# Computing the addresses of eight weight tiles together ahead of their matmuls, in the first expert layer of a mixture-of-experts kernel

## The diff under test

```diff
-                er.append(t.value_load(tb_pe[0:1, w:w + 1], min_val=0, max_val=7 * 1024))
+                er.append(t.alloc_register(f"expert{w}"))
+                t.reg_load(er[w], tb_pe[0:1, w:w + 1])
...
             def window(c, w):
                 n = c * NW + w
+
+                nc.disable_value_cache = False
+                r = t.alloc_register(f"wt{n}")
+                t.reg_add(r, er[w], (c % 4) * 8192)
+                r = t.snap(r, donate=True, min_val=0, max_val=31 * 1024)
+                wa = [ring[:, ds(r + d * 128, 128)] for d in range(ND)]
+                for a in wa:
+                    t.lower_ap(a, for_matmul_weights=True)
...
                 for d in range(ND):
-                    mm = t.matmul(ps, ring[:, ds(er[w] + ((c % 4) * 8192 + d * 128), 128)],
+                    mm = t.matmul(ps, wa[d],
                                   xw[:, w * 2048 + d * WN:w * 2048 + (d + 1) * WN].shape_from_register(sr[w]),
                                   start=(d == 0), stop=(d == ND - 1))
...
+            nc.disable_value_cache = True
             e2 = [t.value_load(tb_e2[0:1, i:i + 1], min_val=0, max_val=7 * 1024) for i in range(NT)]
```

## What the kernel has to compute

```python
xn = _layernorm(x)
router_logits = jnp.einsum('bth,eh->bte', xn, router_w)          # E = 8 experts
topk_values, topk_indices = jax.lax.top_k(router_logits, 2)
topk_weights = softmax(topk_values)
h1 = jnp.einsum('bth,efh->btef', xn, w1) + b1                    # H = 1024, F = 4096
h1 = gelu(h1)
expert_outputs = jnp.einsum('btef,ehf->bteh', h1, w2) + b2
mixed = sum over the two chosen experts of expert_outputs * topk_weights
x = x + attention(xn) + mixed                                    # x: 8 x 2048 x 1024
```

## The kernel as it stood

| | of the kernel before |
|---|---|
| time of the profiled execution | 1848.82 us |
| span of the slowest core (core 3) | 1847.0 us |
| spans of all cores | 1784.0 to 1847.0 us |
| granted TensorE clock, core 3, mean | 0.876 of full speed |
| PE busy | 1488.3 us (81% of the span) |
| weight loads (PEld) busy | 911.5 us (49%) |
| DVE / ACT / POOL busy | 881.7 / 423.3 / 143.3 us |

### One profiled run, no edit

The page is one execution under the profiler, slowest core; times in us unless marked ns, Lnnn a source line. Parts: engine busy times, 40 slices in busy tenths (PEclk is TensorE's granted clock), DMA queues, the critical chain, the costliest instruction groups (busy, mean ns, idle before and its releaser), DMA issues.

```text
span 1847.0 us, 33580 instructions; the slowest of 8 cores (1784.0 to 1847.0 us)
## 1 busy us (share of the span) xinstructions
PE 1488.3 (81%) x9458; PEld 911.5 (49%) x9481; DVE 881.7 (48%) x1623; ACT 423.3 (23%) x833; POOL 143.3 (8%) x186
## 2 busy tenths in 40 slices
PE   2549376899999999999999949999899999996000
PEld 2323165677777777777777723444343444442000
DVE  5402111322222222222222239999888999998026
ACT  6210043444444444444444410000000000000000
POOL 1340052000000000000000000000000000000140
PEclk9779687899889988999889879999999999998555
DMA  9806358666666666666666653888787888974999
GB/s 254 173 12 205 103 151 109 152 149 148 144 128 140 136 137 141 139 145 149 148 141 129 137 130 91 192 190 190 168 189 165 189 194 193 192 168 172 313 310 324
DMA packets 73420, 306.59 MB, mean 166 GB/s; under 512 B 9927, under 2 KB 35143, under 8 KB 64816
## 3 DMA queue, kind: packets, MB, share of 16 engines
q0 software_dynamic: 19408, 168.05, 47.8%
q1 hardware_dynamic: 53856, 136.39, 22.5%
HBM read 364.27 MB, written 78.68 MB: 240 GB/s over the span
## 4 chain that ended last, share of the span: by engine, by line
PE 65%; DMA 15%; DVE 6%; issue 5%; another core or an unknown queue 3%; ACT 2%; POOL 2%; SPq 1%; DVEq 1%; ACTq 0%
PE P L390 41%; PE P L426 19%; DMA hr<-h 10%; DMA big<-y,slots 3%; PE P L338 3%; DVE big L717 2%; DVE big L714 1%; DMA y<-big 1%; DMA ring<-xn,rows 1%; POOL big L796 1%; PE P L373 1%; SPq L843 1%; DMA big<-x 1%; PE P L312 1%
## 5 line engine op out<-in xcount | busy, mean ns | idle before, releaser
L390 PE MATMUL P<-big,ring 128*128 128x0 bf16 x5888 | 775.1, 262 | 14.3 <-ACT big L489 8.1
L390 PEld LDWEIGHTS P<-big,ring 128*128 x5888 | 579.4, 102 | 205.9 <-issue 19.5
L426 PE MATMUL P<-ring,hr 128*128 (+1 forms) x2496 | 561.1, 384 | 66.4 <-DMA hr<-h 28.4
L489 ACT ACTIVATE big<-P,b1w 128x256 bf16<-128x256 f32 x736 | 345.3, 474 | 444.7 <-PE P L390 399.9
L689 DVE COPY big<-big 128x256 bf16 x736 | 168.4, 229 | 562.1 <-ACT big L489 531.3
L426 PEld LDWEIGHTS P<-ring,hr 128*128 128x128 bf16 x2496 | 245.2, 99 | 381.5 <-issue 100.1
L717 DVE SCALAR_TENSOR_TENSOR big<-P,mask,big 128x1024 f32<-128x1024 f32 x333 | 421.2, 1282 | 24.6 <-PE P L426 21.2
L709 DVE SCALAR_TENSOR_TENSOR big<-P,mask,big 128x1024 f32 x77 | 98.8, 1284 | 24.9 <-DVE big L709 13.4
L373 PE MATMUL P<-hr,ring 128*128 128x128 bf16 x368 | 35.7, 257 | 55.0 <-issue 45.1
L749 POOL DMA_DIRECT2D ring<-w1r x32 | 17.1, 535 | 725.7 <-PE P L390 652.5
L725 DVE SCALAR_TENSOR_TENSOR ring<-big,wts,ring 128x1024 f32<-128x1024 f32 x16 | 20.5, 1282 | 97.7 <-DMA ring<-base 84.2
(11 more groups left out here) (131 smaller groups left out, 270.4 us busy)
## 6 DMA issues: line engine op xcount, KB each, us to landing
ring<-w1r POOLq DMA_DIRECT2D x32, 2048.0 KB, 16.4
ring<-w2r POOLq DMA_DIRECT2D x32, 2048.0 KB, 16.5
h<-big SPq DMA_DIRECT2D x96, 224.0 KB, 15.2
hr<-h SPq DMA_DIRECT2D x30, 672.0 KB, 7.6
h<-big SPq DMA_DIRECT2D x96, 192.0 KB, 14.2
hr<-h SPq DMA_DIRECT2D x30, 576.0 KB, 5.6
y<-big SPq DMA_DIRECT2D x32, 512.0 KB, 8.8
big<-x SPq DMA_DIRECT2D x16, 512.0 KB, 16.7
```

Of the source, the lines that this page charges most:

```text
L390: mm = t.matmul(ps, ring[:, ds(er[w] + ((c % 4) * 8192 + d * 128), 128)], xw[:, w * 2048 + d * WN:w * 2048 + (d + 1) * WN].shape_from_regi ...
L426: mm = t.matmul(pr[:, j * 512:(j + 1) * 512], hp[n % 2][:, h0:h0 + 128], rhs, start=(ki == 0), stop=(ki == len(ks) - 1))
L489: s.activation(hw[:, w * WN:(w + 1) * WN], bank[bank_of[n]][:, 0:WN], AF.Gelu, bias=b1w[:, c * NW + w:c * NW + w + 1]).then_inc(a_h, 1)
```

## A guess before measuring

TensorE's serial chain of address, load and matmul was taken to bound the first layer. A stretch falls from 1056 to 960 ns (800 plus 160 exposed), 70 us over 736 stretches: 1848.8 to about 1780 us, range 1720 to 1858 us.

## On the chip

New time over old: 0.8885, so faster.

The changed kernel takes 1642.95 us (median of three runs, 1635.32 to 1647.21 us) against 1855.93 us before; the ratio is 0.8885, with a 95% interval of 0.8765 to 0.9006. It is faster, by about three times as much as was forecast.

The account below looks back on a forecast made before the run.

Parts of the forecast that it names:

- Nothing but TensorE sets the pace, and it isn't the stream of columns: First layer, line 390: matmuls 132 ns apart, 1056 ns for eight; columns of a mean stretch need only about 78 ns each.
- One serial chain of address, load and matmul, of which 86 ns are left without the address: First-layer matmuls: removing the 46 ns address from 132 leaves 86 ns; eight take 688 to 896 ns, say 800.
- Some 160 ns of the bunch stay exposed: Head of each first-layer stretch: about nine register operations, 414 ns if separate, partly hidden behind earlier matmuls; 160 ns exposed.
- The price of a full stretch, 112 ns a matmul: First layer's full stretches: 256 columns take about 112 ns a matmul, 896 ns for eight.
- The sum: First layer: 960 instead of 1056 ns a stretch, 96 ns x 736 stretches = 70 us saved.
- the other stages stay: Everything outside the first layer's matmuls keeps its time, so 1848.8 - 70 gives about 1780 us.
- The way to the other side: Stretch head: register operations all exposed, starving the array; 1102 ns a stretch and more, about 34 us slower, 1885 us; slower 0.13.
- The clock: TensorE, granted 0.91: nearly a fifth of the time at 1.2 GHz, where the stream counts more; a denser stream may hold it up.

## Review

### Why the prediction was right in its direction and wrong in its size

**The main cause.** The first layer was bound by the issue of instructions by TensorE's sequencer, not by the array. Each of its 5888 matmuls had a register instruction that computed the address of its weight tile, and from one to the next 124 ns passed, whether the stretch had 256 columns (109 ns of the array) or a handful (25 ns). The change lets the compiler pack the operations of two tiles into one instruction: four for a stretch of eight matmuls instead of eight, 132 ns apart, so that the sequencer needs about 550 instead of 1041 ns. The mean stretch's stream is 685 ns; the sequencer now runs ahead and the array sets the pace. A chunk (23 stretches, 184 matmuls) fell from 24.3 to 15.8 us.

That the sequencer's time in sum does this, and not that the instructions left the space between matmuls, is shown by two more kernels, one with eight instructions bunched ahead of their stretch and one with four, three of which stand between the matmuls again. The kernel before, timed beside these two, took 1846.63 us; the changed kernel's 1642.95 us is from the first measurement, beside 1855.93 us:

| register instructions of a stretch | between the matmuls | bunched ahead of them |
|---|---|---|
| eight | 1846.63 us | 1745.32 us |
| four | 1653.65 us | 1642.95 us |

With four, the place makes no difference that the runs resolve (0.896 and 0.889 of the kernel before, the latter with an interval of 0.877 to 0.901). With eight, bunching alone is worth about half of the gain, because instructions side by side start 104 ns apart instead of 124; but the sum stays above the stream, and a chunk takes 21 us.

**"Nothing but TensorE sets the pace, and it isn't the stream of columns": right.** The forecast took it from 132 ns between matmuls at a mean of 178 columns. It might have gone further: three short stretches in a row took 132 ns for a matmul like the mean of the chunk, though the array can do such a matmul in 25 ns, so the pace hardly depended on columns.

**"One serial chain of address, load and matmul, of which 86 ns are left without the address": wrong, and the step that failed.** It took 46 ns, the duration of the register instruction, as its price, and ascribed the rest of the 132 to load and matmul. By the starts, the register instruction accounts for 95 of 124 ns (from its start to that of the load behind it) and the pair for 29; in a bunch, with no pair between, it takes 104. With the addresses ready ahead of time, short stretches run at 25 ns a matmul, 200 ns a stretch; the sum had 688 ns for them. And the step credited the place: it took the time as saved because the address left the space between the matmuls, where the four instructions cost no more than ahead of them (1653.65 against 1642.95 us). The duration that the profile gives a register instruction isn't the time that the sequencer needs for it.

**"Some 160 ns of the bunch stay exposed": wrong, some 20 do.** In a run of full stretches the next bundle of addresses starts at 352.32 us while the loads that follow from 352.41 us on belong to a stretch whose addresses are already there; the first matmul that this bundle can serve starts at 353.39 us, 1.07 us later. The Trainium skill, page "TensorE: Matmul & The Clock Gate", section "Part 2: What happens when you issue a matmul", says that the sequencer takes the next instruction as soon as one is committed to the engine; the trace agrees, with that lead of 1.07 us. The lead is used up where a chunk ends in short stretches: once a chunk the array then stands for 0.4 to 0.6 us until the next addresses are there (from 363.48 to 363.88 us, for one), which is about 20 ns for each of 23 stretches.

**The price of a full stretch, 112 ns a matmul: right.** Measured are 109 ns. The same page of the Trainium skill, section "Back-to-back issue gap", gives N/2.4 + 2.5 ns at 2.4 GHz for a matmul without its load, by which an estimate for 256 columns is 109.2 ns, and about 25 ns for very few; the trace agrees with both (109 and 25 ns), though here each matmul has a load. For pairs of load and matmul the section gives 131 ns at 512 columns; the trace doesn't agree, as the second layer's pairs of 512 columns start most often 216 ns apart.

**The sum.** The forecast had 960 ns for a stretch, 70 us in all. Undisturbed it is 685 ns, and at 15.8 us each the chunks alone would be worth 31 x (24.3 - 15.8) = 264 us. The first layer gained 199.5 us. The difference is what the forecast left out altogether, with "the other stages stay" and no term for the DMA engines: a faster first layer asks for its weights in less time. The share of the DMA engines rose from 0.64 to 1.02, stores of `h`, the first layer's result, that had landed within 15.8 us took up to 45.2 us, and as only two staging buffers take turns for them, VectorE waited for a free one, ScalarE for VectorE and the matmuls for ScalarE, 61.4 us in all; on the slowest core such chunks took 24 to 31 us. With the weight loads cut to an eighth from the fifth chunk on the kernel took 1585.78 us and these long chunks were gone.

**The way to the other side,** a bunch of register instructions that starves the array (1885 us in the forecast), would have needed more sequencer time than before. Eight unpacked in a bunch came to about 910 ns for a stretch, less than the 1041 ns of before, so even then the kernel was faster, by 101 us.

**The clock** had little part in it. In the kernel before it fell to 1.2 GHz around the start of each chunk, behind the short stretches at the end of the one before (0.50 of full speed from 807.2 to 809.8 us, for one), and full stretches took 1.6 to 1.7 us there; but the sequencer got ahead in that time, and the next stretches ran at 109 and 25 ns a matmul until the lead was used up. The chunk stayed at the sequencer's sum, 23.9 of 24.3 us, whatever the clock: the chunks from 490.4 and 514.6 us, in windows with a mean granted clock of 0.84, took 24.2 and 24.4 us, and the one from 466.1 us, with 0.93, took 24.3 us. The windows (length, busy us of PE, PEld, DVE, ACT and POOL, granted clock, DMA share, GB/s):

```profile
466.00:490.00 24.00, 23.81 (x183) 17.86 (x182) 6.02 (x30) 10.85 (x23) 0.53 (x1) 0.93 0.64 142
490.00:515.00 25.00, 24.91 (x189) 18.94 (x190) 6.41 (x31) 11.19 (x24) 0.66 (x2) 0.84 0.62 137
515.00:540.00 25.00, 24.84 (x189) 19.02 (x188) 6.44 (x31) 10.89 (x24) 0.93 (x2) 0.84 0.62 137
```

### What to carry to other kernels

Where the pace from matmul to matmul doesn't change with the number of columns, look ahead of the array: count the register instructions and read their starts, not their durations. Addresses that come from a run-time register were cheapest here when they were computed side by side, so that they were packed into few instructions; where these stood mattered little, as long as their sum was shorter than the stream. And before a stage is made faster, see how much of the DMA engines it takes already: at 0.64 there was room for a factor of about 1.5, and the change used it up.

### What the runs showed of the hardware that was not expected

- A register instruction for one tile's address, 46 ns in the profile, stands 104 ns from the next in a bunch and 124 ns from it with a load and a matmul between; one for two tiles, 74 ns in the profile, 132 ns in a bunch and 152 ns with two or with eight pairs between. So 58 ns lie between the end of one and the start of the next in either form, and a second tile's address costs only 28 ns more.
- The issue of a load and a matmul takes little beside that: eight pairs fit into the 152 ns between two register instructions, of which 132 are spent without any pair.
- In the kernel after, the granted clock was 1.00 in chunks in which TensorE ran with hardly a pause, and 0.78 in a chunk in which it waited 13 us behind a store. In the kernel before, TensorE was as busy (24.21 of 24.30 us), but its matmuls started at the pace of the sequencer, and the clock of that chunk was 0.93.
